# Value products of a head group in two blocks in place of three, and the tenth score product one place sooner

## The chip, the cores and the metric

One Trainium2 chip, all 8 of its NeuronCores. Each core runs the same program on 2 of the 16 sequences. The metric is device time in microseconds (us) of the slowest core; a run's time is a little more than the span from the first to the last instruction of that core. Times are compared by their medians over several runs.

## The reference, cut to what matters

A transformer layer on x of shape (16, 512, 128): layer norm, then 16-head causal attention with ALiBi slopes, and a mixture of 32 experts with a shared expert beside it, both added to x. The change lies in the attention alone:

```python
scores = einsum('bhqd,bhkd->bhqk', q, k) / sqrt(8) + alibi
scores = where(causal, scores, -inf)
weights = softmax(scores, axis=-1)
y = einsum('bhqk,bhkd->bhqd', weights, v)
```

## The kernel before, in words

All is written out by hand per engine: each engine (TensorE, VectorE, ScalarE, GpSimd, SyncE) has its own program, which runs in its own fixed order, and engines wait for one another through counting semaphores. There is no planner: the order of the calls in the source is the order on the engine.

The first 110 us or so are the expert part, with attention's projections in between. Then comes the attention loop, over 8 groups of four heads (two sequences, four groups each; `NG` is 8). The loop of lines 1167 to 1200 has the groups n = 0 to 6, and lines 1201 to 1222 write out group 7, whose last steps go by halves. The change touches the loop and the start of group 7.

Within a group the 512 queries and keys are cut into four tiles of 128. Of the 16 pairs (key tile, query tile) the causal mask leaves ten, listed in `SCORES` (line 70): (0,0), (0,1), (0,2), (0,3), (1,1), (1,2), (1,3), (2,2), (2,3), (3,3). The text calls

- s0 to s9 the ten score products of TensorE (`scores`, L1048), one for each pair, all four heads of the group at once. They alternate between two PSUM banks (`take_bank`, lines 909 to 920), so that s(p) waits until the exponential e(p-2) has read its bank.
- e0 to e9 their exponentials on ScalarE (`exponentials`, L554), from PSUM into `weights`, a part of `hidden`.
- mask 0 to mask 3 the clearing of the diagonal blocks on GpSimd (`clear_diagonal`, L427). Mask 3 waits for e9, as (3,3) is the tenth pair.
- v0 to v3 the value products (`multiply`, L1075), one for each key tile: eight TensorE instructions each, with 32 weight columns, 512, 384, 256 and 128 columns long for v0 to v3. v(kb) waits for the exponentials of its key tile (v1: e6, v2: e8, v3: e9) and for mask kb. The four add up in one PSUM bank, `sums_ps`.

Beside them run, for the next groups, the score maxima that stabilise the softmax: five pairs of products (`maxima`, L1027, with the mask of L1016) reduced by VectorE (L778, L776), turned by TensorE (`turn_maxima`, L1038), moved by ScalarE (`move_maxima`, four small copies, L477), and then the queries of the next group are set apart by head: three heads on VectorE (`q_set_apart`, L755) and one on ScalarE (`q_set_apart`, L562). s0 of the next group waits for all four. GpSimd also sets the keys apart (`k_set_apart`, L410).

The sums of a group are copied on ScalarE after e2 of the next group (`move_sums`, L569), turned on TensorE (`turn_sums`, L927) and divided on VectorE. After the fourth group the heads of the first sequence are turned, moved (`move_heads`, L542) and projected (`project_output`, L1093), which happens within group 4.

TensorE's order within group n, before, for n from 1: s0, a pair of maxima products, s1, **v3 of group n-1**, s2, maxima, s3, s4, maxima, the turn of the sums, s5, s6, v0, s7, maxima, the turn of the maxima, s8, maxima, s9, v1, v2. ScalarE's: e0, e1, e2, the copy of the sums, e3 to e7, the moved maxima, e8, the query set apart, (in group 4 the moved heads), e9. GpSimd's: two keys set apart, mask 0, two more, masks 1, 2, 3.

Of the kernel before, what the change touches and what calls it, by code (L numbers as in the profile page):

```python
# [94 lines left out]
def program(nc, dram):  # L95
    with ExitStack() as outer:
# [156 lines left out]
        def bank(*use):  # L253

            if use[:2] == ("score", NG - 1):
                return (score_ps + [quad[:, 2, :], quad[:, 3, :]])[use[2] % 4]
            return score_ps[bank_use[use] % 2]
# [180 lines left out]
        def _(act):  # L438
# [26 lines left out]
            def finish_ffn(b):  # L465
                act.wait_ge(summed, (b + 1) * UNITS)

                act.wait_ge(qk_lo_full, 2 * B)
                if b:
                    act.wait_ge(misc_full, MISC_READY["ffn", b - 1])  # L470
                act.activation(ffn_t[:, :], ffn_ps[:, :], ACT.Identity, bias=bo[:, 0:1]).then_inc(ffn_free, 1)

            def move_maxima(n):

                act.wait_ge(misc_full, MISC_READY["max", n])
                for i in range(TILES):
                    last = act.copy(q_rows[n % GROUPS][R_MAX:R_MAX + 2 * PER, i * P:(i + 1) * P], misc_ps[i * BLOCK:i * BLOCK + 2 * PER, 0:P])  # L477
                last.then_inc(misc_free, 1)
# [61 lines left out]
            def move_heads(b):  # L540
                act.wait_ge(misc_full, MISC_READY["heads", b])
                act.copy(heads_t[:, :], misc_ps[:, :]).then_inc(misc_free, 1)  # L542

            def exponentials(n, p):
                kb, qb = SCORES[p]
                if qb == kb:
                    if n:

                        act.wait_ge(multiplied, (n - 1) * TILES + kb + 1)
                    else:  # L550

                        act.wait_ge(summed, LAST_ROUND + (kb + 1) * PER)
                act.wait_ge(score_full, BANK_READY["score", n, p])
                act.activation(weights[:, kb, :, qb * P:(qb + 1) * P], bank("score", n, p).rearrange("p (j q) -> p j q", j=PER), ACT.Exp).then_inc(score_free, 1)  # L554

            def q_set_apart(n):

                act.wait_ge(misc_free, MISC_FREE["max", n])
                if n >= 2:
                    act.wait_ge(score_full, BANK_READY["score", n - 2, NS - 1])  # L560
                j = PER - 2
                act.mul(q_apart[n % 2][:, j, :], q_rows[n % GROUPS].bitcast(F32), const[:, C_OWN + PER + j:C_OWN + PER + j + 1]).then_inc(q_apart_full, 1)  # L562

            def move_sums(n):
                act.wait_ge(multiplied, (n + 1) * TILES)
                if n:

                    act.wait_ge(misc_full, MISC_READY["sums", n - 1])
                act.copy(sums_t[:, :], sums_ps[:, :]).then_inc(sums_moved, 1)  # L569
# [11 lines left out]
            for n in range(NG - 1):  # L581
                if n:
                    exponentials(n, 0)
                    exponentials(n, 1)
                exponentials(n, 2)
                if n:
                    move_sums(n - 1)
                if n == 0:
                    finish_ffn(1)
                for p in range(3, 8):  # L590
                    exponentials(n, p)
                move_maxima(n + 1)
                exponentials(n, 8)
                q_set_apart(n + 1)
                if n and n % GROUPS == 0:
                    move_heads(n // GROUPS - 1)
                exponentials(n, 9)
            n = NG - 1
            exponentials(n, 0)
            exponentials(n, 1)  # L600
# [295 lines left out]
        def _(pe):  # L896
# [12 lines left out]
            def take_bank(*use):  # L909

                assert BANK[len(bank_uses)] == use
                if use == ("score", NG - 1, 2):

                    pe.wait_ge(max_free, (NG - 1) * NM)
                elif use[:2] == ("score", NG - 1) and use[2] >= 4:
                    pe.wait_ge(score_free, len(bank_uses) - 3)
                elif len(bank_uses) >= 2 and use != ("score", NG - 1, 3):
                    pe.wait_ge(score_free, len(bank_uses) - 1)
                bank_uses.append(use)
                return bank(*use)  # L920

            def tile(i):
                return slice(i * P, (i + 1) * P)
# [30 lines left out]
            def transpose_ffn(b):  # L954
                pe.wait_ge(ffn_free, b + 1)
                take_misc("ffn", b)
                turn(lambda i: ffn_t[:, tile(i)])
# [56 lines left out]
            def mask_diagonal(out, which):  # L1014

                return pe.matmul(out.rearrange("p (j c) -> p j c", j=PER), ident_r[:, :], masks[:, which, :].unsqueeze(1).to_broadcast([P, PER, P]), start=False, stop=True)  # L1016
# [23 lines left out]
            def scores(n, p):  # L1040
                kb, qb = SCORES[p]
                if p == 0:
                    pe.wait_ge(q_apart_full, (n + 1) * PER)
                out = take_bank("score", n, p)

                rows = slice(0, P if qb == kb else ROWS)
                whole = qb == kb and n == NG - 1
                last = pe.matmul(out.rearrange("p (j q) -> p j q", j=PER), k_rows[n % GROUPS][rows, tile(kb)], q_apart[n % 2][rows, :, tile(qb)], start=True, stop=not whole)  # L1048
                if whole:
                    last = mask_diagonal(out, 1)  # L1050
                last.then_inc(score_full, 1)

            def multiply(n, kb):
                b, g = divmod(n, GROUPS)

                pe.wait_ge(score_free, bank_use["score", n, 0] + SCORED[kb])
                if n < NG - 1:
                    pe.wait_ge(masked, n * TILES + kb + 1)
                if kb == 0:
                    if n:  # L1060
                        pe.wait_ge(sums_moved, n)
                    else:
                        pe.wait_ge(ffn_free, B)
                    if n == NG - 1:

                        pe.wait_ge(max_free, n * NM)

                spans = [(sums_ps, 0, TILES)]
                if n == NG - 1:
                    spans = [(half_sums_ps[h], h * HALF, (h + 1) * HALF) for h in range(kb // HALF, 2)]  # L1070
                for out, start, end in spans:
                    first = max(kb, start)
                    for j in range(PER):
                        at = (kb * HEADS + g * PER + j) * (DH + 1)
                        last = pe.matmul(out[32 * j:32 * j + 32, (first - start) * P:(end - start) * P], values[:, b, at:at + 32], weights[:, kb, j, first * P:end * P],  # L1075
                                         start=kb == 0, stop=kb == end - 1)
                last.then_inc(multiplied, 1)

            def turn_sums(n):
                pe.wait_ge(sums_moved, n + 1)  # L1080
                take_misc("sums", n)
                turn(lambda i: sums_t[:, tile(i)])
# [84 lines left out]
            for n in range(NG - 1):  # L1167
                if n:
                    scores(n, 0)
                maxima(n + 1, 2)  # L1170
                if n:
                    scores(n, 1)
                    multiply(n - 1, 3)
                    scores(n, 2)
                maxima(n + 1, 3)
                if n:
                    scores(n, 3)
                scores(n, 4)
                maxima(n + 1, 4)
                if n:  # L1180
                    turn_sums(n - 1)
                else:
                    transpose_ffn(1)
                scores(n, 5)
                scores(n, 6)
                multiply(n, 0)
                scores(n, 7)
                if n + 2 < NG:
                    maxima(n + 2, 0)
                turn_maxima(n + 1)  # L1190
                scores(n, 8)
                if n + 2 < NG:
                    maxima(n + 2, 1)
                scores(n, 9)
                if n and n % GROUPS == 0:
                    turn_heads(n // GROUPS - 1)
                multiply(n, 1)
                multiply(n, 2)
                if n and n % GROUPS == 0:
                    project_output(n // GROUPS - 1)  # L1200
            n = NG - 1
            scores(n, 0)
            scores(n, 1)
            multiply(n - 1, 3)
            for p in range(2, 5):
                scores(n, p)
            turn_sums(n - 1)
# [105 lines left out]
```

## Time and profile before

| what | value |
|---|---|
| time, median of 3 runs | 196.3 us (195.97 to 198.66) |
| the profiled execution's own time | 197.44 us |
| its span, slowest of 8 cores | 195.7 us (cores: 190.9 to 195.7) |
| TensorE busy | 178.0 us, 91% of the span |
| VectorE busy | 127.5 us, 65% |
| ScalarE busy | 103.8 us, 53% |
| GpSimd busy | 102.6 us, 52% |

In the rows PE is TensorE's products, PEld its weight loads (which may run ahead of the products), DVE is VectorE, ACT is ScalarE, POOL is GpSimd. A matmul's shown duration overlaps the next one's start, so steps of TensorE are read as differences of start times.

### The profile page before, as it was taken

The numbers are of one execution on the slowest core, as the hardware profiler recorded it, in microseconds if no ns is written. First come the engines' busy times: TensorE is split into PE (matmuls) and PEld (weight loads), VectorE is DVE, ScalarE is ACT, GpSimd is POOL, SyncE is SP. The second block draws the span as 40 slices with busy tenths as digits, with TensorE's granted clock in tenths as the row PEclk, the third lists the DMA queues.
The fourth block names the chain that finished last, engine by engine and source line by source line (L and its number), as shares of the span: only waits on it lengthen the run. The fifth ranks groups of instructions, "written<-read, shape, count | busy, mean of one in ns | idle before, by whom it ended". The sixth has DMA issues, their size and how long they took to land.

```text
span 195.7 us, 2720 instructions; the slowest of 8 cores (190.9 to 195.7 us)
## 1 busy us (share of the span) xinstructions
PE 178.0 (91%) x872; PEld 110.6 (57%) x872; DVE 127.5 (65%) x270; ACT 103.8 (53%) x203; POOL 102.6 (52%) x110
## 2 busy tenths in 40 slices
PE   5698099996999997999999999999999999998993
PEld 2285077684666654666766664737464647463542
DVE  2349967989561448354557558888888887885202
ACT  2378215455211531231264547787878786787960
POOL 3647700206992499995255931849493938422100
PEclk9969859999999999999999999999999999999999
DMA  5999300059999929887000000303031201000001
GB/s 120 245 288 268 93 0 2 11 125 221 229 174 240 201 68 223 210 203 169 0 0 0 3 0 0 82 9 75 14 66 25 60 0 54 5 0 0 0 3 54
DMA packets 11750, 17.32 MB, mean 89 GB/s; under 512 B 1976, under 2 KB 5432, under 8 KB 11576
## 3 DMA queue, kind: packets, MB, share of 16 engines
q1 hardware_dynamic: 11688, 16.63, 36.6%
q0 software_dynamic: 48, 0.52, 1.0%
q8 instruction: 7, 0.11, 0.3%
q14 instruction: 7, 0.06, 0.1%
HBM read 13.35 MB, written 0.66 MB: 72 GB/s over the span
## 4 chain that ended last, share of the span: by engine, by line
PE 66%; DVE 18%; ACT 7%; issue 4%; DMA 2%; POOL 1%; POOLq 0%; SPq 0%; DVEq 0%; ACTq 0%
PE sums_ps L998 14%; PE score_pair L1048 9%; PE sums_ps L1075 6%; PE quad L931 6%; PE quad L933 6%; PE quad L932 6%; DVE gate_up L755 5%; PE quad L1027 5%; ACT hidden L554 3%; ACT kq_rows L477 3%; PE quad L1016 3%; PE misc_ps L927 2%; DMA const<-in_const 2%; DVE hidden L733 2%; PE score_pair L1027 1%
## 5 line engine op out<-in xcount | busy, mean ns | idle before, releaser
L554 ACT ACTIVATE hidden<-score_pair 128x512 f32<-128x512 f32 x76 | 43.7, 598 | 16.7 <-PE score_pair L1048 14.9
L463 ACT ACTIVATE hidden<-quad 128x512 f32<-128x512 f32 x34 | 20.4, 599 | 53.1 <-PE quad L933 53.0
L384 POOL TENSOR_TENSOR hidden<-hidden,raw 128x512 f32<-128x512 f32 x32 | 41.0, 1304 | 12.7 <-DVE hidden L733 10.6
L733 DVE TENSOR_TENSOR hidden<-quad,hidden 128x512 f32<-128x512 f32 x34 | 23.3, 690 | 29.3 <-PE quad L933 26.7
L931 PE MATMUL quad<-xt_hi,gate_up 128*128 128x512 f32 x66 | 34.7, 525 | 7.4 <-DVE hidden L733 7.4
L778 DVE TENSOR_REDUCE parts<-quad 128x4 f32<-128x1024 f32 x28 | 33.9, 1223 | 6.9 <-PE quad L1027 6.6
L427 POOL TENSOR_SCALAR_AFFINE_SELECT hidden<-hidden 128x512 f32<-128x512 f32 x28 | 17.8, 636 | 32.3 <-ACT hidden L554 32.3
L998 PE MATMUL sums_ps<-hidden,wd 128*128 128x512 f32 x68 | 32.8, 592 | 0.0
L1048 PE MATMUL score_pair<-gate_up,kq_rows 120*128 120x512 f32 (+1 forms) x76 | 32.0, 453 | 0.5 <-ACT hidden L554 0.2
L932 PE MATMUL quad<-xt_hi,gate_up 128*128 128x512 f32 x66 | 27.1, 411 | 0.0
L933 PE MATMUL quad<-xt_lo,gate_up 128*128 128x512 f32 x66 | 27.1, 411 | 0.0
L410 POOL TENSOR_TENSOR gate_up<-kq_rows,const 128x512 fp32r<-128x512 f32 x24 | 24.5, 1041 | 0.0
L1027 PE MATMUL quad<-gate_up,kq_rows 120*128 120x512 f32 x70 | 23.9, 408 | 0.1
L1075 PE MATMUL sums_ps<-hidden,values 128*32 128x256 f32 (+3 forms) x240 | 21.4, 436 | 0.7 <-ACT hidden L554 0.4
L931 PEld LDWEIGHTS quad<-xt_hi,gate_up 128*128 128x128 f32 x66 | 13.2, 199 | 14.9 <-DVE hidden L733 8.7
L1048 PEld LDWEIGHTS score_pair<-gate_up,kq_rows 120*128 120x128 f32 (+1 forms) x76 | 13.9, 190 | 13.6 <-ACT hidden L554 6.8
L755 DVE TENSOR_SCALAR gate_up<-kq_rows,const 128x512 fp32r<-128x512 f32 x29 | 16.6, 626 | 3.0 <-ACT kq_rows L477 2.5
L998 PEld LDWEIGHTS sums_ps<-hidden,wd 128*128 128x128 f32 x68 | 12.5, 189 | 7.5 <-issue 5.0
L932 PEld LDWEIGHTS quad<-xt_hi,gate_up 128*128 128x128 f32 x66 | 13.2, 200 | 6.2 <-issue 4.1
L1027 PEld LDWEIGHTS quad<-gate_up,kq_rows 120*128 120x128 f32 x70 | 13.2, 190 | 3.3 <-issue 1.0
L933 PEld LDWEIGHTS quad<-xt_lo,gate_up 128*128 128x128 f32 x66 | 13.0, 197 | 3.2
L374 POOL TENSOR_TENSOR gate_up<-raw,gate_up 128x512 fp32r<-128x512 f32 (+2 forms) x10 | 10.9, 1108 | 5.0 <-ACT gate_up L442 5.0
(138 smaller groups left out, 204.7 us busy)
## 6 DMA issues: line engine op xcount, KB each, us to landing
raw<-wt_rows SPq DMA_DIRECT2D x32, 256.0 KB, 4.6
kq_rows<-kq_split SPq DMA_DIRECT2D x24, 128.0 KB, 2.9
wd<-in_wd SPq DMA_DIRECT2D x1, 1088.0 KB, 13.0
raw<-in_wg SPq DMA_DIRECT2D x3, 256.0 KB, 6.2
raw<-in_wu SPq DMA_DIRECT2D x3, 256.0 KB, 8.1
x_rows<-in_x SPq DMA_DIRECT2D x2, 256.0 KB, 4.1
kq_rows<-in_fixed POOLq DMA_DIRECT2D x1, 512.0 KB, 10.3
out<-result SPq DMA_DIRECT2D x1, 256.0 KB, 2.3
```

Source lines behind the costliest of these rows:

```text
L384: pool.tensor_tensor(slot, slot, spread[:, c % SPREAD_RING, r % CHUNK, :], ALU.mult).then_inc(weighted, 1)
L554: act.activation(weights[:, kb, :, qb * P:(qb + 1) * P], bank("score", n, p).rearrange("p (j q) -> p j q", j=PER), ACT.Exp).then_inc(score ...
L733: V.tensor_tensor(slot, up_ps[k % 2], slot, ALU.mult).then_inc(hidden_full, 1)
L755: V.tensor_scalar(out[n % 2][:, j, :], rows[n % GROUPS].bitcast(F32), const[:, own + j:own + j + 1], None, ALU.mult).then_inc(done, 1)
L778: V.tensor_reduce(out[:, (4, 5, 3, None, 2)[r], :], ps.rearrange("p i (j k) -> p j i k", j=PER), AX.XY, ALU.max, negate=True).then_inc(don ...
L931: pe.matmul(out, lhs[0], rhs[0], start=True, stop=False)
L932: pe.matmul(out, lhs[1], rhs[0], start=False, stop=False)
L933: return pe.matmul(out, lhs[0], rhs[1], start=False, stop=True)
L998: pe.matmul(ffn_ps[:, :], wd[:, tile(u)], hidden[:, k % HIDDEN_RING, :], start=u == 0, stop=u == UNITS - 1).then_inc(summed, 1)
L1027: last = pe.matmul(out.rearrange("p (j k) -> p j k", j=PER), q_rows[g][0:ROWS, tile(qb)], k_apart[n % 2][0:ROWS, :, tile(kb)], start=True, ...
L1048: last = pe.matmul(out.rearrange("p (j q) -> p j q", j=PER), k_rows[n % GROUPS][rows, tile(kb)], q_apart[n % 2][rows, :, tile(qb)], start= ...
L1075: last = pe.matmul(out[32 * j:32 * j + 32, (first - start) * P:(end - start) * P], values[:, b, at:at + 32], weights[:, kb, j, first * P:e ...
```

## The change

In the loop, TensorE does v3 of a group behind v2 of the same group, and no longer between s1 and s2 of the next group (and of group 7). s9 goes ahead of the last pair of maxima products, right behind s8. ScalarE does e9 right behind e8, ahead of the query that it sets apart and of the moved heads.

```diff
@@ -591,10 +591,10 @@
                     exponentials(n, p)
                 move_maxima(n + 1)
                 exponentials(n, 8)
+                exponentials(n, 9)
                 q_set_apart(n + 1)
                 if n and n % GROUPS == 0:
                     move_heads(n // GROUPS - 1)
-                exponentials(n, 9)
             n = NG - 1
             exponentials(n, 0)
             exponentials(n, 1)
@@ -1170,7 +1170,6 @@
                 maxima(n + 1, 2)
                 if n:
                     scores(n, 1)
-                    multiply(n - 1, 3)
                     scores(n, 2)
                 maxima(n + 1, 3)
                 if n:
@@ -1189,19 +1188,19 @@
                     maxima(n + 2, 0)
                 turn_maxima(n + 1)
                 scores(n, 8)
+                scores(n, 9)
                 if n + 2 < NG:
                     maxima(n + 2, 1)
-                scores(n, 9)
                 if n and n % GROUPS == 0:
                     turn_heads(n // GROUPS - 1)
                 multiply(n, 1)
                 multiply(n, 2)
+                multiply(n, 3)
                 if n and n % GROUPS == 0:
                     project_output(n // GROUPS - 1)
             n = NG - 1
             scores(n, 0)
             scores(n, 1)
-            multiply(n - 1, 3)
             for p in range(2, 5):
                 scores(n, p)
             turn_sums(n - 1)
```

## Rows read from the trace of the kernel before

**Rows 1.** Busy time by engine (matmul, weight load, VectorE, ScalarE, GpSimd) in group 2.
```profile
core 6: us, PE busy (x) PEld busy (x) DVE busy (x) ACT busy (x) POOL busy (x), PEclk, DMA share, GB/s
132.15:141.78 9.63, 9.58 (x61) 5.34 (x61) 8.36 (x14) 7.76 (x17) 6.46 (x8) 1.00 0.20 43
```
**Rows 2.** The chain of waits, end of group 2: start, us, what.
```profile
138.21 0.44 PE score_pair L1048
...
138.73 0.60 ACT hidden L554
...
140.45 1.29 DVE gate_up L755 x3
...
141.78 0.52 PE score_pair L1048
```
**Rows 3.** Timeline of TensorE, group 2: start, us, engine, line, what.
```profile
132.15 0.50 PE L1048 MATMUL score_pair<-gate_up,kq_rows 128*128 128x512 f32 x1
132.49 0.64 PE L1027 MATMUL quad<-gate_up,kq_rows 120*128 120x512 f32 x2
132.96 0.40 PE L1048 MATMUL score_pair<-gate_up,kq_rows 120*128 120x512 f32 x1
133.35 0.43 PE L1075 MATMUL sums_ps<-hidden,values 128*32 128x128 f32 x8
133.71 0.50 PE L1048 MATMUL score_pair<-gate_up,kq_rows 120*128 120x512 f32 x1
...
138.14 0.50 PE L1048 MATMUL score_pair<-gate_up,kq_rows 128*128 128x512 f32 x1
...
141.78 0.50 PE L1048 MATMUL score_pair<-gate_up,kq_rows 128*128 128x512 f32 x1
```
**Rows 4.** Timeline of ScalarE, end of group 2 and e0 of group 3.
```profile
139.36 1.06 ACT L477 CAST kq_rows<-misc_ps 8x128 fp32r<-8x128 f32 x4
140.44 0.60 ACT L554 ACTIVATE hidden<-score_pair 128x512 f32<-128x512 f32 x1
140.94 0.71 ACT L562 ACTIVATE gate_up<-kq_rows,const 128x512 fp32r<-128x512 f32 x1
141.55 0.59 ACT L554 ACTIVATE hidden<-score_pair 128x512 f32<-128x512 f32 x1
142.38 0.60 ACT L554 ACTIVATE hidden<-score_pair 128x512 f32<-128x512 f32 x1 [0.25 <-PE score_pair L1048]
```
**Rows 5.** Timeline of GpSimd: mask 3 of groups 1 and 2.
```profile
132.57 0.64 POOL L427 TENSOR_SCALAR_AFFINE_SELECT hidden<-hidden 128x512 f32<-128x512 f32 x1 [2.17 <-ACT hidden L554]
...
142.20 0.64 POOL L427 TENSOR_SCALAR_AFFINE_SELECT hidden<-hidden 128x512 f32<-128x512 f32 x1 [2.17 <-ACT hidden L554]
```
**Rows 6.** Timeline of TensorE's weight loads: v2 of group 2.
```profile
141.09 0.16 PEld L1075 LDWEIGHTS sums_ps<-hidden,values 128*32 128x32 f32 x8 [0.62 <-ACT hidden L554]
```
**Rows 7.** Timeline of TensorE: v3 of group 6, within group 7.
```profile
182.92 0.43 PE L1075 MATMUL sums_ps<-hidden,values 128*32 128x128 f32 x8 [0.24 <-POOL hidden L427]
```
**Rows 8.** Timeline of TensorE, group 4: s7, the projection, s0 of group 5.
```profile
157.42 0.50 PE L1048 MATMUL score_pair<-gate_up,kq_rows 128*128 128x512 f32 x1
...
161.62 1.16 PE L1093 MATMUL misc_ps<-wo,heads_t 128*128 128x128 f32 x8
162.53 0.48 PE L1048 MATMUL score_pair<-gate_up,kq_rows 128*128 128x512 f32 x1
```
**Rows 9.** Timeline of ScalarE: the moved heads of group 4, the sums copied in group 7.
```profile
160.84 0.57 ACT L542 COPY heads_t<-misc_ps 128x512 f32<-128x512 f32 x1
...
183.52 0.59 ACT L569 COPY sums_t<-sums_ps 128x512 f32<-128x512 f32 x1
```
**Rows 10.** Timeline of core 0: VectorE's and GpSimd's instructions in one stretch.
```profile
68.69 2.32 DVE L755 TENSOR_SCALAR gate_up<-kq_rows,const 128x512 fp32r<-128x512 f32 x3
...
69.28 1.44 POOL L389 TENSOR_TENSOR kq_split<-passing,kq_split 128x512 fp32r<-128x512 f32 x1 [0.58 <-ACT kq_split L505]
```
**Rows 11.** Timeline of core 6, the same two lines.
```profile
72.25 3.59 DVE L755 TENSOR_SCALAR gate_up<-kq_rows,const 128x512 fp32r<-128x512 f32 x3
...
72.84 1.30 POOL L389 TENSOR_TENSOR kq_split<-passing,kq_split 128x512 fp32r<-128x512 f32 x1 [0.18 <-ACT kq_split L505]
```

## The prediction, made before the result was known

> **What bounds the kernel now.** I read the page's busy times first, then the attention loop by windows, one window from s0 to the next s0. A group of the loop takes 9.63 us with TensorE's records busy for 9.58, VectorE for 8.36 and ScalarE for 7.76 [rows 1]; four of the windows read like that one, group 4 is longer by the projection. So TensorE looks full, but that is only half of the story: the chain of waits leaves TensorE in every group. From s7 it goes to e7, to the moved maxima, to the three queries that VectorE sets apart, and back to s0 of the next group [rows 2]. The timelines of the engines then give the two halves of a group. From s0 to s7 TensorE works without a wait worth naming, 138.14 - 132.15 = 5.99 us [rows 3]; what is taken out there shortens the group. From s7 to the next s0 it is 141.78 - 138.14 = 3.64 us [rows 3], and those are set by ScalarE and VectorE; TensorE's work there, v1 and v2 included, lies beside. v2 even waits for e8: it starts at 141.09, and e8 ends at 140.44 + 0.60 = 141.04 [rows 4, 6].
>
> The change moves v3 from the first half, where TensorE's time counts, to the end of the second, where it doesn't, but where what v3 waits for has to be there in time.
>
> **The first half, s0 to s7.** From s1 to s2 there are now 0.75 us (132.96 to 133.71), with v3 in between [rows 3]. Two products without a block between them stand 0.23 apart (the pair at 132.49 takes 0.47 up to s1) [rows 3]. Without v3, s2 would come at 132.96 + 0.23, 1.04 after s0, in place of 1.56. But s2 needs the bank that e0 frees. e0 starts 0.60 after s0 (141.78 to 142.38) and takes 0.60 [rows 3, 4], and an exponential lets TensorE go 0.05 after its end (141.04 to 141.09, above). So s2 starts 1.25 after s0, a wait of 0.21 that v3 hid until now. The saving is 1.56 - 1.25 = 0.31 a group. The product behind a score that had to wait stands 0.34 off and not 0.23 (s0 at 132.15, next at 132.49 [rows 3]); behind v3 it is the same today, so nothing more comes off. The limits of this term: 0 (another wait appears further on) and 0.63 (0.52 from s1 to s2 and 0.11 behind it, no wait at all). I take 0.31, since the row of e0 leaves little room. s5 to s7 move up with the rest: their exponentials have idle time ahead of them, and VectorE, 8.36 busy in a group, has over 1 us of slack.
>
> **The second half, s7 to s0.** Nothing changes as far as e8: it starts 140.44 - 138.14 = 2.30 after s7 [rows 3, 4]. Then e9 comes in the place of the query set apart, 0.50 behind (140.44 to 140.94) [rows 4]. s9 is there by then: right behind s8 it waits only for e7, which ended at 139.33 [rows 2]. GpSimd's mask 3 starts 0.65 after e9 does (141.55 to 142.20) [rows 4, 5]. v3 starts 0.78 after mask 3 does (132.57 to 133.35) [rows 3, 5], and that this is a wait and not chance shows in group 7, where TensorE sat idle ahead of v3 until GpSimd was done [rows 7]. From v3 to the score product behind it there are 0.36 (133.35 to 133.71) [rows 3]. Sum: 2.30 + 0.50 + 0.65 + 0.78 + 0.36 = 4.59, against 3.64 now: 0.95 more. The queue behind v3 on TensorE is all of the next group: s0 and its maxima can't pass it.
>
> Two other releases of s0 stay below that. VectorE's three queries end as before, at 3.64. ScalarE's query now starts at 2.30 + 0.50 + 0.50 = 3.30, takes 0.71 [rows 4] and lets s0 go at about 4.05. v2 starts near 2.95 and needs at most the 0.69 until 141.78 [rows 3, 6], so it is done by 3.64, and TensorE stands for about 0.6 us ahead of v3. Of the other queues: GpSimd has been idle for 2.17 us ahead of mask 3 [rows 5], so it starts at once, and the keys behind it only get earlier. The maxima products that s9 goes ahead of come some 0.2 later, and VectorE wants them only behind its queries, at 140.45 + 1.29 = 141.74 [rows 2]. SyncE's row transfers wait for s9 of the group four before, which gets earlier too; nothing of the change issues or moves a transfer.
>
> **Mask 3 beside VectorE's queries.** Mask 3 now starts 3.45 after s7. VectorE's three queries run from 140.45 for 1.29 us [rows 2], up to 3.60: for 0.14 or so both work. They don't do so in the trace of before, so the price is bounded by the one place where L755 meets GpSimd. There, three take 2.32 on core 0 and 3.59 on core 6, and not 1.29; GpSimd's own instruction took 1.44 on core 0 and 1.30 on core 6 [rows 10, 11]. So GpSimd loses between 0 and 0.14, and I take the middle, 0.07. If VectorE's last query loses, up to 0.64, it ends near 4.24, still ahead of v3.
> The Trainium skill ("SBUF — State Buffer", section "Who interferes with whom") says that VectorE in the modes that take two ports and GpSimd share a pair of memory ports, which is locked for a whole instruction: the second to come is blocked, not slowed. These rows agree in kind; by the rule alone mask 3 would wait the full 0.14, which is the rival below.
>
> **Sum.** Groups 1, 2, 3, 5 and 6: -0.31 + 0.95 + 0.07 = +0.71 each, +3.55. Group 0 has no v3 in its first half, so nothing to save: +0.95 + 0.07 = +1.02. Group 4: the projection starts 161.62 - 157.42 = 4.20 after s7 [rows 8]. After the change it waits for v3, 4.23 + 0.07 + 0.36 = 4.66. The moved heads, now behind e9, would let it go at 160.84 - 157.42 + 0.50 + 0.57 + 0.05 = 4.54 [rows 4, 8, 9]. So +0.46, less 0.31: +0.15. Group 7 loses v3 from its front, but its ScalarE runs e0, e1, the copy of the sums (at 183.52, no idle ahead of it [rows 9]) and the exponentials behind it on end, so that at most 0.63 and likely 0.1 comes off: -0.10. Together 3.55 + 1.02 + 0.15 - 0.10 = +4.62, say 4.6.
> The profiled execution took 197.44 us, 1.74 over its span of 195.7; by the sum it would have taken 202.0. The median of the runs is 196.3, 1.1 below that execution, and the loop is the same in both: **196.3 + 4.6 = 200.9 us.**
>
> **Rivals.**
> 1. **The lock in full.** Mask 3 waits 0.14 in each group in place of 0.07: 6.5 groups' worth, +0.5, 201.4. For it: GpSimd asks second in every group, as on core 0. Against it: core 6, where it lost nothing.
> 2. **ScalarE's query is the bound.** If mask 3 came quickly enough, s0 would still go no earlier than 4.05, against 3.64. Groups 1, 2, 3, 5, 6: -0.31 + 0.41 = +0.10; group 0 +0.41; group 4 +0.03; group 7 -0.10: +0.8, 197.1. For it: GpSimd is idle. Against it: mask 3's 0.64 and its start 0.65 after e9 are in all of its rows.
> 3. **The other side: v3 as part of one block.** If v3 flows behind v2 with no wait, a group loses 0.63 in front and pays at most 0.36 behind: -0.27, seven times, -1.9, 194.4. It decides at one point: mask 3 must be over by about 3.55 after s7, and all four queries be set apart by 3.9. For it: TensorE is busy 9.58 of 9.63 [rows 1], so that work saved on it seems to be worth its time. Against it: my chain has mask 3 over at 4.1.
> 4. **The granted clock.** It is 1.00 now in the loop, the 2.4 GHz level [rows 1]. With 0.6 us of new idle time in each group the grant may fall to 1.2 GHz; the 0.23 of a product would double, and a group hit by it would take some 9 us more: 210 or above. Against it: TensorE already stands idle ahead of v3 in group 7 [rows 7], and no row of the loop that I read shows a lower grant.
>
> **How the numbers follow.** My forecast has 0.72, the lock in full 0.15, ScalarE's query 0.07, the other side 0.03, the clock 0.03. 2% is 3.9 us, and about what a measurement of this kernel can tell from no change; the bound is 200.2. The forecast with its unknown terms is from 198.5 (the full 0.63 saved in groups 1 to 6, -1.9, and mask 3 loses nothing, -0.45) to 202.8 (nothing saved in front, +1.9). Nearly three quarters of its 0.72 lie above 200.2: 0.52; with 0.13 of the lock and the clock's 0.03 that is 0.68 for slower. Faster by over 2% would need far more than rival 3's 1.9 us: 0.02. The rest, 0.30, is within 2%. The range 198.5 to 202.8 leaves out rivals 2, 3 and 4, 0.13, and little of the others.
>
> **What would show it.** In the timeline of TensorE a group of the loop has 10.3 to 10.4 us: 5.7 from s0 to s7 and 4.6 to 4.7 from s7 to s0. The weight load of v3 waits for GpSimd, and that of s2 for e0. The chain of waits goes through e8, e9, mask 3 and v3 in place of VectorE's queries. Mask 3 reads 0.64 to 0.78. Group 4 is longer by only 0.1 to 0.2. I am wrong if s0 follows v3 by a wait for ScalarE (rival 2), if v3 follows v2 with no idle time (rival 3), or if the granted clock in the loop is below 1.00 (rival 4); and wrong in the size if the first half is not near 5.7.

## The result, and the profile after

The changed kernel took 201.06 us in the median (200.5 to 201.82, 4 runs) against 196.13 us (195.84 to 198.66) for the kernel before beside it: a ratio of 1.0245, 95% interval 1.0193 to 1.0297, or 3.8 to 5.8 us more. The forecast was 200.9 us. The interval holds 2%, so that slower is clear, and slower by over 2% is not. Some executions of these kernels run longer at a lower granted clock, the kernel before among them; each ratio compares the others alone, and experiment 6 has only one of those, too few for an interval.

Two groups of the loop in the profile after, by windows from s0 to the next s0 (columns as in rows 1), group 1 and group 4:

```profile
122.38:132.63 10.25, 9.63 (x65) 5.49 (x61) 8.12 (x14) 7.71 (x16) 6.50 (x9) 1.00 0.20 42
...
153.16:164.33 11.17, 11.12 (x78) 6.86 (x74) 8.26 (x14) 8.19 (x17) 7.42 (x10) 1.00 0.03 7
```

A group takes 10.25 us and not 9.63 [rows 1]. TensorE's records are hardly busier than before, 9.63 against 9.58: the added time is idle time, and the granted clock stays at 1.00, the 2.4 GHz level. The timeline of TensorE in group 2 shows where it stands:

```profile
132.63 0.50 PE L1048 MATMUL score_pair<-gate_up,kq_rows 128*128 128x512 f32 x1
132.97 0.63 PE L1027 MATMUL quad<-gate_up,kq_rows 120*128 120x512 f32 x2
133.44 0.94 PE L1048 MATMUL score_pair<-gate_up,kq_rows 120*128 120x512 f32 x2
134.22 0.39 PE L1027 MATMUL quad<-gate_up,kq_rows 120*128 120x512 f32 x1
...
138.32 0.50 PE L1048 MATMUL score_pair<-gate_up,kq_rows 128*128 128x512 f32 x1
...
140.69 1.28 PE L1075 MATMUL sums_ps<-hidden,values 128*32 128x384 f32 x16
142.55 0.43 PE L1075 MATMUL sums_ps<-hidden,values 128*32 128x128 f32 x8 [0.58 <-POOL hidden L427]
142.90 0.50 PE L1048 MATMUL score_pair<-gate_up,kq_rows 128*128 128x512 f32 x1
```

Against [rows 3]: the first half, s0 to s7, is 138.32 - 132.63 = 5.69 (5.99 before), the second, s7 to s0, 142.90 - 138.32 = 4.58 (3.64 before). v1 and v2 (the 16 at 140.69) are through by 141.97; then TensorE is idle for 0.58 until GpSimd's mask 3, and s0 can't pass v3. The weight loads name the wait within "x2" at 133.44, that of s2 for e0, which starts at 133.88:

```profile
133.88 0.19 PEld L1048 LDWEIGHTS score_pair<-gate_up,kq_rows 120*128 120x128 f32 x1 [0.49 <-ACT hidden L554]
```

The timelines of ScalarE, VectorE and GpSimd at the end of group 2, with [rows 4, 5] to compare:

```profile
140.62 1.09 ACT L554 ACTIVATE hidden<-score_pair 128x512 f32<-128x512 f32 x2
141.59 0.72 ACT L562 ACTIVATE gate_up<-kq_rows,const 128x512 fp32r<-128x512 f32 x1
...
140.62 1.28 DVE L755 TENSOR_SCALAR gate_up<-kq_rows,const 128x512 fp32r<-128x512 f32 x3
...
139.58 0.63 POOL L427 TENSOR_SCALAR_AFFINE_SELECT hidden<-hidden 128x512 f32<-128x512 f32 x1 [2.20 <-ACT hidden L554]
141.77 0.63 POOL L427 TENSOR_SCALAR_AFFINE_SELECT hidden<-hidden 128x512 f32<-128x512 f32 x1 [1.56 <-ACT hidden L554]
142.37 2.04 POOL L410 TENSOR_TENSOR gate_up<-kq_rows,const 128x512 fp32r<-128x512 f32 x2
```

e8 and e9 are now one pair, and the query comes behind them. Mask 3 starts 3.45 after s7 (141.77 - 138.32), and v3 0.78 later, as worked out. VectorE's three queries run until 141.90 beside its first 0.13; it takes 0.63 all the same.

The chain of waits tells this less plainly, and is worth reading once for that:

```profile
139.58 0.63 POOL hidden L427
140.21 1.53 issue
...
141.77 0.65 POOL hidden L427
142.41 0.14 issue
142.55 0.43 PE sums_ps L1075 x8
```

It goes from v3 to mask 3 and then to mask 2, the instruction before on GpSimd, with 1.53 us of "issue" in between. The row of mask 3 itself says what that was: a wait for ScalarE, for e9.

The loop's whole account, from s7 of group 0 to the end of the last instruction: first two rows of the kernel before (core 6), then two of the kernel after (core 5).

```profile
118.86 0.50 PE L1048 MATMUL score_pair<-gate_up,kq_rows 128*128 128x512 f32 x1
...
193.03 0.42 DVE L834 TENSOR_TENSOR result<-quad,x_rows 128x256 f32<-128x256 f32 x1 [0.30 <-PE quad L1114]
```

```profile
117.78 0.50 PE L1048 MATMUL score_pair<-gate_up,kq_rows 128*128 128x512 f32 x1
...
196.03 0.42 DVE L834 TENSOR_TENSOR result<-quad,x_rows 128x256 f32<-128x256 f32 x1 [0.30 <-PE quad L1114]
```

74.59 us became 78.67: +4.08, within the interval of the measured difference. On all eight cores it was 74.5 to 74.6 before and 78.7 to 78.8 after, +4.2 by their medians. s7 of group 0 itself, ahead of anything that the edit moves, falls between 114.0 and 118.9 on the eight cores before and between 114.3 and 117.8 after, with a median of 116.0 in both.

### The profile page after: what moved, and what is told of

It reads as the page before. It is cut to its first block, busy times and chain, and to the rows that moved or that the text cites. A ratio compares the mean times of both kernels' runs of the same rounds, so it can differ in the third digit from the quotient of the medians.

```text
span 198.8 us, 2720 instructions; the slowest of 8 cores (195.4 to 198.8 us)
## 1 busy us (share of the span) xinstructions
PE 178.5 (90%) x872; PEld 110.8 (56%) x872; DVE 126.4 (64%) x270; ACT 103.1 (52%) x203; POOL 102.9 (52%) x110
## 4 chain that ended last, share of the span: by engine, by line
PE 64%; DVE 12%; issue 7%; ACT 6%; DMA 3%; POOL 3%; SPq 2%; POOLq 0%; ACTq 0%; DVEq 0%
PE sums_ps L998 15%; PE score_pair L1048 9%; PE sums_ps L1075 6%; PE quad L931 6%; PE quad L933 6%; PE quad L932 6%; PE quad L1027 5%; ACT hidden L554 4%; DMA raw<-in_wu 3%; POOL hidden L427 3%; PE quad L1016 3%; PE misc_ps L927 2%; DVE hidden L733 2%; PE score_pair L1027 1%; PE quad L1075 1%
## 5 line engine op out<-in xcount | busy, mean ns | idle before, releaser
L554 ACT ACTIVATE hidden<-score_pair 128x512 f32<-128x512 f32 x76 | 42.7, 598 | 21.2 <-PE score_pair L1048 18.5
L384 POOL TENSOR_TENSOR hidden<-hidden,raw 128x512 f32<-128x512 f32 x32 | 40.8, 1302 | 11.1 <-DVE hidden L733 9.4
L1075 PE MATMUL sums_ps<-hidden,values 128*32 128x256 f32 (+3 forms) x240 | 20.7, 434 | 4.0 <-POOL hidden L427 3.5
L755 DVE TENSOR_SCALAR gate_up<-kq_rows,const 128x512 fp32r<-128x512 f32 x29 | 16.2, 612 | 3.0 <-ACT kq_rows L477 2.5
L1075 PEld LDWEIGHTS sums_ps<-hidden,values 128*32 128x32 f32 x240 | 5.4, 108 | 15.7 <-ACT hidden L554 10.0
```

The lines of the kernel that those rows point to most:

```text
L384: pool.tensor_tensor(slot, slot, spread[:, c % SPREAD_RING, r % CHUNK, :], ALU.mult).then_inc(weighted, 1)
```

## The experiments

In each, a group's time is that of the profiled execution, s0 to s0 or s7 to s7. Experiments 1 to 4 went together, then 5 to 8, then 9 and 10. Each ratio is against runs of the kernel before on the same chip. Lines added or taken out shift the line numbers of some by a few; the names of the tiles stay.

### 1. v3 alone

The changed kernel with ScalarE's order and s9's place undone:

```diff
                 exponentials(n, 8)
-                exponentials(n, 9)
                 q_set_apart(n + 1)
...
                     move_heads(n // GROUPS - 1)
+                exponentials(n, 9)
...
                 scores(n, 8)
-                scores(n, 9)
                 if n + 2 < NG:
                     maxima(n + 2, 1)
+                scores(n, 9)
```

> Only the value product moves: v3 behind v2 of its own group; s9 and e9 stay where they were before the change. Theory (the chain e9, mask 3, v3 sets s0): e9 starts 3.41 us after s7 (behind ScalarE's query) in place of 2.80, so mask 3 at 4.06, v3 at 4.84, s0 at 5.20 against 3.64 before. Groups 1, 2, 3, 5, 6: +1.56 - 0.31 = +1.25 each; group 0 +1.56; group 4, where e9 stands behind the moved heads too, +1.19; group 7 -0.10: +8.9, some 205.0 us, a group of 10.9 us. Rival (ScalarE's query, put behind e9, is what costs): the query is back in its place, so s0 would go 3.64 to 3.9 after s7, a group of 9.3 to 9.6 us, 194 to 196 us.

Measured: 205.43 us (204.67 to 205.91), ratio 1.0505 (1.0442 to 1.0567); a group takes 10.88 us. From its timeline of TensorE, s7, v3 and s0:

```profile
138.10 0.50 PE L1048 MATMUL score_pair<-gate_up,kq_rows 128*128 128x512 f32 x1
...
142.94 0.43 PE L1075 MATMUL sums_ps<-hidden,values 128*32 128x128 f32 x8 [1.25 <-POOL hidden L427]
143.30 0.50 PE L1048 MATMUL score_pair<-gate_up,kq_rows 128*128 128x512 f32 x1
```

5.20 from s7 to s0, to the hundredth. The wait of v3 for GpSimd is 1.25 and not 0.58: an exponential that starts 0.61 later moves s0 by as much. The rival, that the query behind e9 is what costs, falls: the query was in its old place here.

### 2. s9 and e9 alone

The kernel before with only ScalarE's order and s9's place changed, v3 left between s1 and s2 (the diff is the one above with the signs turned round).

> Only s9 and e9 come sooner; v3 stays between s1 and s2 of the next group. Theory: v3 has time now, and its wait of 0.06 for mask 3 goes, but ScalarE's query lies behind e9, so s0 waits for it: 4.05 us after s7 against 3.64. Groups 0 and 5 +0.41, groups 1, 2, 3, 6 +0.35 each, group 4 +0.3: +2.5, some 198.6 us, a group of 9.98 us, with s0's weight load waiting for ScalarE's query (L562) and not for VectorE's. Rival (only the chain of mask 3 costs; the query has room): 196.1 us or less, a group of 9.6 us.

Measured: 198.41 us (197.55 to 200.61), ratio 1.0123 (1.0061 to 1.0184); a group takes 9.97 us.

```profile
137.49 0.50 PE L1048 MATMUL score_pair<-gate_up,kq_rows 128*128 128x512 f32 x1
...
141.54 0.50 PE L1048 MATMUL score_pair<-gate_up,kq_rows 128*128 128x512 f32 x1 [0.39 <-ACT gate_up L562]
```

s0 goes 4.05 after s7, and its wait is for L562, ScalarE's query. So the change has two costs, 0.41 by the query and 0.95 by mask 3, one behind the other: in the changed kernel the second hides the first.

### 3. The tenth pair masked on TensorE

The changed kernel, with one more product behind s9 that adds the mask in PSUM, and no mask 3:

```diff
-                whole = qb == kb and n == NG - 1
+                whole = qb == kb and (n == NG - 1 or p == NS - 1)
...
-                clear_diagonal(n, 3)
...
-                if n < NG - 1:
-                    pe.wait_ge(masked, n * TILES + kb + 1)
+                if n < NG - 1 and kb < TILES - 1:
+                    pe.wait_ge(masked, n * (TILES - 1) + kb + 1)
```

> The changed kernel with the tenth pair masked on TensorE, as group 7 does (one more product behind s9, in PSUM, ahead of e9), and mask 3 gone from GpSimd. Theory: v3 waits for e9 alone, over at 3.40 after s7; v3 starts by 3.5 and is through at 3.86; then ScalarE's query, at 4.05, is the last release of s0. Groups 1, 2, 3, 5, 6: -0.31 + 0.41 = +0.10 each, group 0 +0.41, group 4 about 0, group 7 -0.10: +0.8, some 196.9 us, a group of 9.7 us. Rival (the order itself costs: v1, v2 and v3 in one block, s9 ahead of the maxima): as the changed kernel, 200.3 us or more, a group of 10.25 us.

Measured: 200.13 us (199.02 to 201.43), ratio 1.023 (1.018 to 1.028); a group takes 10.49 us. My number was wrong by 3 us, and a group took even longer than the rival's. But the wait for mask 3 is gone; another has come. s7 and s0 on TensorE, then VectorE and GpSimd:

```profile
139.17 0.50 PE L1047 MATMUL score_pair<-gate_up,kq_rows 128*128 128x512 f32 x1
...
143.98 0.50 PE L1047 MATMUL score_pair<-gate_up,kq_rows 128*128 128x512 f32 x1 [0.69 <-DVE gate_up L754]
...
141.47 2.45 DVE L754 TENSOR_SCALAR gate_up<-kq_rows,const 128x512 fp32r<-128x512 f32 x3
...
141.03 2.22 POOL L410 TENSOR_TENSOR gate_up<-kq_rows,const 128x512 fp32r<-128x512 f32 x2
```

VectorE's three queries take 2.45 us, not 1.28. GpSimd, with no mask 3 to wait for, starts the next two keys right behind mask 2, 1.86 after s7, and so works beside VectorE. In the changed kernel mask 3 holds the keys back until 142.37, behind VectorE's end. I had missed that a wait on GpSimd kept the two engines apart. Experiment 9 tests this.

### 4. Mask 3 twice

```diff
                 clear_diagonal(n, 3)
+                pool.wait_ge(masked, n * (TILES + 1) + TILES)
+                clear_diagonal(n, 3)
...
-                    pe.wait_ge(masked, n * TILES + kb + 1)
+                    pe.wait_ge(masked, n * (TILES + 1) + kb + 1 + kb // (TILES - 1))
```

> The changed kernel with mask 3 of each group in the loop done twice, one behind the other (the second changes nothing in the data). Theory: the mask lies on the chain in each of seven groups, so each grows by one more mask with its wait, 0.64 to 0.72: +4.5 to +5.0 over the changed kernel, 205 to 206 us, a group of 10.9 to 11.0 us. Rival (GpSimd has been idle ahead of the mask and has room): no change, 200 to 201 us, a group of 10.25 us.

Measured: 205.77 us (205.29 in the fastest), ratio 1.0524 (1.0466 to 1.0582); a group takes 10.98 us.

```profile
141.28 0.50 PE L1050 MATMUL score_pair<-gate_up,kq_rows 128*128 128x512 f32 x1
...
146.22 0.43 PE L1077 MATMUL sums_ps<-hidden,values 128*32 128x128 f32 x8 [1.28 <-POOL hidden L427]
146.58 0.50 PE L1050 MATMUL score_pair<-gate_up,kq_rows 128*128 128x512 f32 x1
```

5.30 from s7 to s0, 0.72 over the changed kernel's 4.58: one mask and its wait. Idle as GpSimd is ahead of mask 3, the whole of the added mask is on the path.

### 5. s9 back behind the maxima

The changed kernel with only the two lines of `scores(n, 9)` put back behind `maxima(n + 2, 1)`.

> The changed kernel with s9 back behind the last pair of maxima products; e9 and v3 as changed. Theory: e9 starts 2.80 us after s7 because ScalarE is busy until then, and s9 is there in either place (near 2.4 at the latest), so nothing changes: within 0.5 us of the changed kernel, a group of 10.25 us. Rival (s9's place matters, since it sets when e9 can begin): e9 and all behind it come later, by up to 0.6 us a group, +4 us.

Measured: 200.19 us (199.89 to 202.58), ratio 1.0243 (1.0174 to 1.0312); a group takes 10.28 us. s9 starts 1.83 after s7 there (137.83 to 139.66), e9 2.8 at the earliest: it waits for its turn on ScalarE and not for s9, whose place does nothing.

### 6. ScalarE's query on GpSimd

As experiment 3, and `act.mul` of the query replaced by a product on GpSimd behind mask 2:

```diff
                 clear_diagonal(n, 2)
+                pool.wait_ge(misc_free, MISC_FREE["max", n + 1])
+                if n >= 1:
+                    pool.wait_ge(score_full, BANK_READY["score", n - 1, NS - 1])
+                set_apart(n + 1, [PER - 2], q_rows, C_OWN + PER, q_apart, q_apart_full)
```

> As the kernel with the tenth pair's mask on TensorE, and the query that ScalarE sets apart in the loop goes to GpSimd, which is idle there; VectorE sets its three apart at the same time. If the two engines can work side by side: GpSimd's 1.04 us beside VectorE's 1.29, all four ready 3.6 after s7, s0 behind v3 at 3.86: groups of 9.5 us, some 195.5 us. If they block each other (the lock that the Trainium skill tells of in SBUF - State Buffer, Who interferes with whom): 1.04 + 1.29 one after the other from 2.31, s0 at 4.7 or later, a group of 10.3 us or more, 200 us or more, with VectorE's three queries shown longer than 1.29 together.

Measured: 205.46 us (203.21 to 206.79), without an interval, so that its rows say more than its time. On core 6, the slowest, VectorE and GpSimd in group 2, and s0 behind them:

```profile
141.42 3.73 DVE L757 TENSOR_SCALAR gate_up<-kq_rows,const 128x512 fp32r<-128x512 f32 x3
...
141.47 3.40 POOL L410 TENSOR_TENSOR gate_up<-kq_rows,const 128x512 fp32r<-128x512 f32 x3 [0.46 <-ACT kq_rows L480]
...
145.21 0.75 PE L1050 MATMUL score_pair<-gate_up,kq_rows 128*128 128x512 f32 x1 [1.98 <-DVE gate_up L757]
```

The second branch, and more of it: 3.73 for VectorE's 1.28, as the two keys stand behind the query on GpSimd. That is groups 2 and 3 of this core, where GpSimd's query won the first turn; in groups 0, 1 and 4, where VectorE's did, it was 2.84 to 2.85.

### 7. The query halved, and 8. s2 between two maxima

Both are built on experiment 3, and went before its cause was known. In 7 ScalarE sets apart only the first 256 positions and VectorE, behind its three, the rest; in 8, besides, s2 goes between the two products of the maxima pair behind it, and the copy of the sums ahead of e2:

```diff
-                act.mul(q_apart[n % 2][:, j, :], q_rows[n % GROUPS].bitcast(F32), ...
+                act.mul(q_apart[n % 2][:, j, 0:S // 2], q_rows[n % GROUPS][:, 0:S // 2].bitcast(F32), ...
...
+                V.tensor_scalar(q_apart[n % 2][:, j, S // 2:], q_rows[n % GROUPS][:, S // 2:].bitcast(F32), ...
...
-                    scores(n, 2)
-                maxima(n + 1, 3)
+                maxima(n + 1, 3, (lambda: scores(n, 2)) if n else None)
```

> As the kernel with the tenth pair's mask on TensorE, and ScalarE's query is halved: ScalarE sets apart its first 256 positions and VectorE, behind its three, the other 256. Theory: ScalarE is through at about 3.75 after s7, VectorE at 3.85, v3 at 3.86, so that s0 goes at 3.87 in place of 4.05: groups 1, 2, 3, 5, 6 -0.08 each against the kernel before, group 0 +0.23, group 4 -0.2, group 7 -0.10: -0.5, some 195.6 us, a group of 9.55 us. Rival (the query is not the last release there, v3 is): no faster than the kernel with the mask on TensorE, 196.9 us, 9.7 us a group.

> As the kernel with the halved query, and s2 goes between the two maxima products of the pair behind it (so that e0 is over when s2 comes), with the copy of the sums ahead of e2 on ScalarE. Theory: the wait of 0.31 us of s2 for e0 in each of groups 1 to 6 is gone, the first half takes 5.36 and not 5.67 us: -1.9 against the kernel with the halved query, some 193.7 us, a group of 9.2 us. Rival (the wait only moves to s5 or s6, whose exponentials come later by the copy): at most -0.5, a group of 9.5 us.

Measured: 7 took 201.0 us (200.14 to 201.49), ratio 1.0242 (1.0207 to 1.0277); 8 took 202.32 us (201.71 in the fastest), ratio 1.0321 (1.0281 to 1.0362). Neither number of mine held. In 7 the half query had to stand behind VectorE's three, which took 2.45 as in experiment 3; so it says nothing of the query as a bound. In 8 the first half grew to 5.90, and the wait went to s4, for e2 (the weight load of s4):

```profile
135.81 0.19 PEld L1051 LDWEIGHTS score_pair<-gate_up,kq_rows 128*128 128x128 f32 x1 [0.49 <-ACT hidden L553]
```

### 9. The keys held back

As experiment 3, with one wait on GpSimd ahead of the keys that stand behind mask 2:

```diff
+                pool.wait_ge(q_apart_full, (n + 1) * PER)
                 k_set_apart(n + 2, [3, 0])
```

> As the kernel with the tenth pair's mask on TensorE, and GpSimd waits, ahead of the two keys behind mask 2, until the queries of the group are set apart (so that it works on nothing of its own while VectorE sets its three apart). New theory for that kernel's 200.1: without mask 3 ahead of them the keys began at once, 1.86 us after s7, and VectorE's three queries took 2.45 beside them in place of 1.28, so that s0 came 4.81 after s7. Held back, VectorE's three take 1.28 again, and s0 goes at 4.05 to 4.15 (ScalarE's query, and TensorE's own row of products, which starts v1 at 2.61 and runs 1.5 with v2 and v3): a group of 9.7 to 9.8 us, some 197 us. Rival (what holds s0 there is something else than the keys): 4.8 again, 10.5 us a group, 200 us.

Measured: 197.56 us (194.94 to 198.53, 12 runs), ratio 1.0052 (1.001 to 1.0094); a group takes 9.73 us. VectorE, GpSimd, and the weight load of s0:

```profile
140.12 1.28 DVE L755 TENSOR_SCALAR gate_up<-kq_rows,const 128x512 fp32r<-128x512 f32 x3
...
141.89 2.04 POOL L410 TENSOR_TENSOR gate_up<-kq_rows,const 128x512 fp32r<-128x512 f32 x2 [2.19 <-ACT gate_up L562]
...
141.86 0.19 PEld L1048 LDWEIGHTS score_pair<-gate_up,kq_rows 128*128 128x128 f32 x1 [0.21 <-ACT gate_up L562]
```

One wait more on GpSimd, and the ratio to the kernel before falls from 1.023 in experiment 3 to 1.0052, the group from 10.49 to 9.73. VectorE's three are at 1.28 and GpSimd's two at 2.04 again; s0 goes 4.05 after s7 (137.81 to 141.86), and the row names ScalarE's query as the release. Experiment 3's miss is explained by the keys beside the queries.

### 10. The keys held back, the query halved

Experiments 7 and 9 together.

> As the kernel with the halved query, with the keys held back in the same way. If ScalarE's query is the last release, halving it lets s0 go at 3.9 and a group takes 9.55 us, 195.6 us. If TensorE's own products are (v1 at 2.61 and 1.5 us for v1 to v3), s0 goes at 4.05 to 4.1 as with the whole query: 9.7 us a group, some 196.8 us.

Measured: 197.19 us (195.29 to 198.33, 12 runs), ratio 1.0048 (1.0012 to 1.0084); a group takes 9.74 us. s0 still goes 4.05 after s7 and its wait is for VectorE's half query now, but that was over at 141.30 and s0 starts at 141.50:

```profile
140.95 0.35 DVE L764 TENSOR_SCALAR gate_up<-kq_rows,const 128x256 fp32r<-128x256 f32 x1
...
140.06 1.50 PE L1077 MATMUL sums_ps<-hidden,values 128*32 128x384 f32 x24
141.50 0.50 PE L1050 MATMUL score_pair<-gate_up,kq_rows 128*128 128x512 f32 x1
```

v1 to v3 start at 140.06 and s0 follows 1.44 later, as in experiment 9 (140.42 to 141.86): TensorE's own products are a bound there too, at the same 4.05 as the query. No version here beats the kernel before.

## Why the prediction came out as it did, point by point

- **The first half.** Forecast 5.99 - 0.31 = 5.68; measured 5.66 in group 1 and 5.69 in group 2, the ends of what groups 1 to 6 show. That v3 cost 0.63 there and its removal brings only half of it, as s2 then waits for e0, held; the weight load of s2 shows the wait.
- **The second half.** The sum of five steps was 4.59, without the term for VectorE beside mask 3; measured 4.58 to 4.60 in all groups but group 4. Experiments 1 and 4 moved two terms of this sum (e9 by 0.61, the mask by 0.72), and s0 moved by the same amounts.
- **Mask 3 beside VectorE's queries.** This is the step that was mis-sized: I took 0.07 a group, 0.49 over the seven groups of the sum (rival 1 counts 6.5). It is nothing: mask 3 takes 0.63 (0.64 before) and v3 follows 0.78 after its start, as before. The lock in full, rival 1, falls with it. That GpSimd and VectorE do block each other is shown by experiments 3, 6 and 9. Why 0.13 us at mask 3's beginning cost nothing could be read before: [rows 10, 11] run three queries together, and taken one by one, the query that ran on VectorE when L389 began is, on core 0 and on core 6,

```profile
69.08 0.48 DVE L755 TENSOR_SCALAR gate_up<-kq_rows,const 128x512 fp32r<-128x512 f32 x1
...
72.25 0.70 DVE L755 TENSOR_SCALAR gate_up<-kq_rows,const 128x512 fp32r<-128x512 f32 x1
```

  On core 0 it had 0.28 to go (69.56 - 69.28) and L389 lost 0.14, 1.44 against 1.30; on core 6 it had 0.11 to go (72.95 - 72.84) and L389 lost nothing. GpSimd came second on both cores, so that core 6 does not speak against its coming second, as rival 1 has it, and the middle of the two is no measure of this overlap. In these rows the loss is what VectorE has left, less 0.14, and 0.13 left costs nothing. That the mask, another instruction than L389, would lose in the same way with more left was not run. Nor was this the only place where L755 meets GpSimd: on core 6 the third query stood beside L384 (from 74.09), so that the 3.59 is not the price of L389 alone.
- **Group 4.** Forecast +0.15, measured 11.17 against 162.53 - 151.42 = 11.11: +0.06. The projection's later start (+0.40) and the shorter first half (-0.34) nearly cancel, as worked out; the forecast's +0.46 has the 0.07 in it.
- **Groups 0 and 7.** s7 to s0 in group 0 is 4.60 (117.78 to 122.38), +0.95, where I had +1.02 with that 0.07 in it. From s0 of group 7 to the end it is 11.62 and was 11.73, -0.11 against -0.10.
- **The sum.** Forecast 4.62, measured over the loop 4.08 on the two slowest cores and 4.2 by the medians of all eight; 0.49 of the gap of 0.54 is the term above. The medians of the times differ by 4.9, so that the forecast's 200.9 is nearer to 201.06 than its parts warrant: that is luck. The 0.7 or so beyond the loop is most likely scatter ahead of it, where the time of the slowest core varies by more than that and the cores' median does not move; that is not shown.
- **The other rivals.** ScalarE's query (2) is a bound at 4.05 as worked out (experiment 2), and lies hidden behind mask 3. The block of three without a wait (3) was not run as such: experiment 10 comes nearest, with the queries set apart 3.85 after s7 and no wait within the block, and a group takes 9.74 there against 9.63. The product of the mask, 0.23 on TensorE, is part of that: v1 starts 2.61 after s7 and not 2.37 as in the changed kernel. The clock (4) stayed at 1.00 in the loop of the changed kernel, on all eight cores.
- **What I said the profile would show.** The weight loads of v3 and s2 wait as forecast. A group has 10.24 to 10.27 and not 10.3 to 10.4, and s7 to s0 takes 4.58 to 4.60 and not 4.6 to 4.7, by the 0.07 that is not there; and the chain of waits doesn't name e8 and e9, it goes by way of mask 2.

## What to carry to other kernels

Work taken from a stretch that TensorE fills is only worth what the next wait leaves of it; and where that work comes to stand at the end of a stretch, add up what it waits for, step by step, from the last common point: here e9, the mask and the block itself came to 0.95 us in each group, against 0.31 saved. A wait can be of use to others: mask 3 kept GpSimd's keys away from VectorE's queries, and taking it out cost as much as it gave until another wait took its place. Where two engines overlap, read the rows one instruction at a time: how long the first still has to run decides what the second loses. Doubling one step (experiment 4) is a cheap way to learn whether it is on the path, however idle its engine looks.

## What the runs showed of the hardware that was not expected

GpSimd's products beside VectorE's queries: VectorE's three took 2.45 us in place of 1.28, GpSimd's two 2.22 in place of 2.04 (experiments 3 and 9, the same work but for one wait). One by one, the two keys and the first two queries of experiment 3:

```profile
141.03 1.04 POOL L410 TENSOR_TENSOR gate_up<-kq_rows,const 128x512 fp32r<-128x512 f32 x1
141.47 0.88 DVE L754 TENSOR_SCALAR gate_up<-kq_rows,const 128x512 fp32r<-128x512 f32 x1
142.03 1.22 POOL L410 TENSOR_TENSOR gate_up<-kq_rows,const 128x512 fp32r<-128x512 f32 x1
142.27 1.26 DVE L754 TENSOR_SCALAR gate_up<-kq_rows,const 128x512 fp32r<-128x512 f32 x1
```

Alone a key takes 1.04 and a query 0.48. The first query came while the first key had 0.60 to go, and lost 0.40; the second key came while that query had 0.32 to go, and lost 0.18; the second query came while that key had 0.98 to go, and lost 0.78. Each time the one who came second lost what the other still had to run, less 0.14 for GpSimd and 0.20 for VectorE. The Trainium skill ("SBUF — State Buffer", section "Who interferes with whom") says that VectorE, in a mode that takes two ports, and GpSimd exclude each other for a whole instruction: the second to come is blocked until the first's is over. These rows agree but for the 0.14 and 0.20, and so does mask 3 of the changed kernel, which came second with 0.13 to go and lost nothing; that VectorE's queries run in that mode no run here shows.

In experiment 6, on core 6, TensorE stood idle for 1.98 us ahead of s0 of group 3; the clock was granted in full up to there and at 0.52, near the 1.2 GHz level, in the 2.8 us behind it. Windows around that s0 (columns as in rows 1):

```profile
141.00:145.20 4.20, 2.23 (x28) 0.99 (x26) 4.12 (x5) 1.46 (x4) 3.40 (x4) 1.00 0.44 94
145.20:148.00 2.80, 2.79 (x7) 2.19 (x8) 2.23 (x2) 1.32 (x3) 1.27 (x2) 0.52 0.00 0
```

After the 1.99 us ahead of the next s0, at 158.21, the stretch from 160 to 163 reads 0.61. That is rival 4 of the prediction, in a kernel that idles longer; no other core had such idle times in two groups in a row (cores 2 and 3 had one, ahead of group 1), and the grant stayed at 1.00 in their loops. The idle 0.58 of the changed kernel brought it about on none of its cores. The 1.25 of experiment 1 did not ahead of groups 1 to 6, but ahead of group 7 it was followed by a lower grant on three of the eight cores. On core 5, where s0 of group 7 is at 188.19 (columns as in rows 1):

```profile
188.40:191.70 3.30, 3.30 (x10) 2.44 (x10) 0.00 (x0) 2.32 (x5) 0.00 (x0) 0.50 0.00 0
```

From that s0 to the end core 5 takes 12.44 us, against 11.62 in the changed kernel. The other five cores idle as long there and keep 1.00; what tells them apart is open.
